# Projection rows in four transfers, fold pairs in islands of two, feed-forward rows a step sooner

**Profile.** How to read it: one execution, slowest core, us unless ns; L and a number is a source line. 1 busy time by engine, 2 the same in 40 slices (tenths; PEclk the granted TensorE clock), 3 DMA queues, 4 the chain that set the end, 5 groups by cost and what they waited for, 6 DMA issues and landing times. The chain is left out here.

```text
span 1962.8 us, 36613 instructions
## 1 busy us (share of the span) xinstructions
PE 1882.3 (96%) x14096; PEld 1613.8 (82%) x14096; DVE 1045.7 (53%) x2015; ACT 671.8 (34%) x1356; POOL 557.3 (28%) x546
## 2 busy tenths in 40 slices
PE   4989999999999999999999999599999999999999
PEld 3868888888988888898888889478877788888887
DVE  6624555455455545545554554468879963333322
ACT  2234444444444444444444444221111241111111
POOL 3015335434533543453354344331111100000000
PEclk9999999999999999999999999899999999999999
DMA  6323223222322322233232224623334040101010
GB/s 222 133 90 82 88 63 107 76 72 88 97 86 64 107 76 71 88 97 86 64 107 77 70 89 129 182 73 97 96 93 123 17 166 22 43 16 49 2 41 22
DMA packets 166581, 165.65 MB, mean 84 GB/s; under 512 B 8640, under 2 KB 123840, under 8 KB 166528
## 3 DMA queue, kind: packets, MB, share of 16 engines
q1 hardware_dynamic: 162096, 156.27, 26.3%
q10 hardware_dynamic: 4432, 8.65, 1.2%
HBM read 131.08 MB, written 33.82 MB: 84 GB/s over the span
## 5 line engine op out<-in xcount | busy, mean ns | idle before, releaser
L485 POOL TENSOR_TENSOR x_prob<-x_prob,x_share 128x256 f32<-128x256 f32 x256 | 157.5, 615 | 634.4 <-DVE x_share L652 627.3
L82 PE MATMUL x_ps<-w_cT_hi,w_space_hi 128*128 128x258 f32 x1024 | 299.8, 293 | 5.7 <-DVE w_space_lo L676 5.7
L83 PE MATMUL x_ps<-w_cT_lo,w_space_hi 128*128 128x258 f32 x1024 | 290.9, 284 | 0.0
L84 PE MATMUL x_ps<-w_cT_hi,w_space_lo 128*128 128x258 f32 x1024 | 289.3, 283 | 0.0
L676 DVE TENSOR_TENSOR w_space_lo<-x_ps,w_space_hi 128x512 fp32r<-128x512 f32 x256 | 164.6, 686 | 124.2 <-ACT w_space_hi L775 91.6
L669 DVE COPY x_mix<-x_ps 128x512 f32<-128x512 f32 x256 | 176.1, 688 | 85.4 <-PE x_ps L84 84.0
L82 PE MATMUL x_ps<-x_pT_hi,x_cn_hi 128*128 128x512 f32 x512 | 211.3, 413 | 1.5 <-DVE x_mix L669 1.5
L82 PEld LDWEIGHTS x_ps<-w_cT_hi,w_space_hi 128*128 128x128 f32 x1024 | 194.4, 190 | 12.7 <-DVE w_space_lo L676 8.8
L764 ACT ACTIVATE x_prob<-x_ps,x_negmax 128x257 f32<-128x257 f32 x256 | 121.9, 476 | 241.2 <-DVE x_negmax L647 241.2
L84 PE MATMUL x_ps<-x_pT_hi,x_cn_lo 128*128 128x512 f32 x512 | 201.4, 393 | 0.0
L83 PE MATMUL x_ps<-x_pT_lo,x_cn_hi 128*128 128x512 f32 x512 | 199.9, 390 | 0.0
(11 more groups left out here) (205 smaller groups left out, 3552.3 us busy)
## 6 DMA issues: line engine op xcount, KB each, us to landing
e_raw_T<-ctx_T SPq DMA_DIRECT2D x64, 514.0 KB, 4.0
e_raw_n<-ctx_nat SPq DMA_DIRECT2D x64, 512.0 KB, 3.6
q<-q_q ACTq DMA_DIRECT2D x16, 512.0 KB, 2.8
e_q<-q SPq DMA_DIRECT2D x16, 512.0 KB, 4.2
o_hi<-x_o_hi SPq DMA_DIRECT2D x32, 256.0 KB, 2.5
o_lo<-x_o_lo SPq DMA_DIRECT2D x32, 256.0 KB, 3.0
a_oT_hi<-o_hi SPq DMA_DIRECT2D x16, 512.0 KB, 4.4
a_oT_lo<-o_lo SPq DMA_DIRECT2D x16, 512.0 KB, 5.6
```

Of the source, the lines that this page charges most:

```text
L82: pe.matmul(out, lhs[0], rhs[0], start=start, stop=False)
L83: pe.matmul(out, lhs[0], rhs[1], start=False, stop=False)
L84: return pe.matmul(out, lhs[1], rhs[0], start=False, stop=stop)
L485: pool.tensor_tensor(prob[:, i, 0:KT * P], prob[:, i, 0:KT * P], share[:, i:i + 1].to_broadcast([P, KT * P]), ALU.mult)\
```

**Starting point.**

| What | Value |
|---|---|
| Median of three runs | 1963.73 us |
| Profiled execution, its own time | 1964.6 us |
| Span of that execution | 1962.8 us |
| Busy TensorE matmul, VectorE, ScalarE, GpSimd | 96%, 53%, 34%, 28% |
| Mean granted TensorE clock of the core | 0.989 |
| TensorE busy in 0 to 30, 1500 to 1530, 1530 to 1560 us | 3.65, 30.00, 26.48 us |
| First transposes of the normalised rows on TensorE | start 25.19 us |
| Matmuls of a mixing chunk, start to start (207.29 and 207.98 us are three apart) | 0.23 us |
| Sixteen matmuls of the output product, start to start (213.22 and 214.31 us) | 1.09 us |
| Roundings of three turned tiles in a row on ScalarE, the last after the step with the wait of rows 3 | 1447.74, 1464.80, 1489.32 us |
| Longest single wait of TensorE, at the start of `heads_and_mlp`, for the input rows | 15.9 us |

**Task.**

```python
x = x + cross_attention(layernorm(x), ctx)    # layernorm twice, then gamma, beta; 16 heads of 64
x = x + head_attention(layernorm(x))          # per token: softmax(Q) @ (softmax(K)^T V), 16 heads of 32
xn = layernorm(x)
x = x + (silu(xn @ wg.T) * (xn @ wu.T)) @ wd.T   # 512 -> 1536 -> 512, weights int32 / 127
```

**Patch.** Four places are edited. In the projection the first 512 rows come in four transfers, each with a semaphore of its own; VectorE takes the statistics of each as it lands, and waits for the identity, gamma and beta only ahead of the affine step. GpSimd starts its first two weight subtractions after the first scaling of the rows, and the other six after the second. TensorE waits for the low parts of the weights one by one. In the cross attention the folds 0 and 1 follow the last chunk of the third context, 2 and 3 the first chunk of the fourth, 4 and 5 its third. VectorE's order is shifted with them. In the tiles, the first rows of the feed-forward are loaded at the start of step 10 and not at its end; of the eight first weights three (not four) are rounded in step 0, ahead of the exponentials (not behind them), the other five in step 1.

```diff
-def norm_moments(dve, chain, src, stats, moments, shifted, tiles, asked):
+def norm_moments(dve, chain, src, stats, moments, shifted, tiles, asked, loaded=None):
     for i in range(tiles):
+        if loaded:
+            dve.wait_ge(loaded[i], 16)
         ins = dve.bn_stats(stats[:, i, :], src[:, i, :])
...
         ps = s.psum()
+        x_first = [s.sem(f"x_first{i}") for i in range(TT)]
         once, x_loaded, q_stored = s.sem("once"), s.count("x_loaded", 16), [s.count(f"q_stored{m}", 16, 16)
         normed, early = s.count("normed", 1), s.sem("early")
-        DVE_STEPS = 5
+        DVE_STEPS, SCALED = 5, 3
         dve_chain = s.sem("dve_chain")
...
-            load(bass.ds(0, N))
+            for i in range(TT):
+                sp.dma_start(xin[:, i, :], x[i * P:(i + 1) * P, :]).then_inc(x_first[i], 16)
+            sp.sem_inc(x_loaded.sem, 16)
             sp.dma_start(ident[:, :], identity).then_inc(once, 16)
...
                     if t == 0:
+                        if k == 0:
+                            pool.wait_ge(dve_chain, SCALED)
+                        else:
+                            pool.wait_ge(normed.sem, normed.at(0, 1))
                         for n in range(2) if k == 0 else range(2, len(pieces)):
...
             def normalise(t, chain):
-                dve.wait_ge(x_loaded.sem, x_loaded.at(t, 16))
-                norm_moments(dve, chain, xin, stats, moments, shifted, TT, var_ready)
+                if t > 0:
+                    dve.wait_ge(x_loaded.sem, x_loaded.at(t, 16))
+                norm_moments(dve, chain, xin, stats, moments, shifted, TT, var_ready,
+                             x_first if t == 0 else None)
                 dve.wait_ge(rstd_done.sem, rstd_done.at(t, 1))
...
             def split_x(t):
+                if t == 0:
+                    dve.wait_ge(once, 48)
                 for c in range(DC):
...
-            dve.wait_ge(once, 48)
             for t in range(TURNS):
...
                         turn_x(t + 1)
-                    if t == 0 and j % 4 == 0:
-                        pe.wait_ge(weights.lo_done, j + 4)
                     for c in range(DC):
+                        if t == 0 and j % 4 == 0:
+                            pe.wait_ge(weights.lo_done, j + c + 1)
                         if j == 0:
...
                 mix_chunk(t, 2, 2)
+                mix_chunk(t, 2, 3)
                 if more:
                     fold_pair(t, 1, 0)
-                mix_chunk(t, 2, 3)
-                if more:
                     fold_pair(t, 1, 1)
                 for c in range(DC):
                     mix_chunk(t, 3, c)
-                    if more:
+                    if more and c % 2 == 0:
                         fold_pair(t, 1, 2 + c)
+                        fold_pair(t, 1, 3 + c)
                 out_half(t, 0)
...
                         keep_last(t)
-                    if more:
-                        low_fold(t, 1, 2 + c)
-                    else:
+                    if more and c > 0:
+                        low_fold(t, 1, 1 + c)
+                    elif not more:
                         w_low(dve, range(2 * c + 1, 2 * c + 3, 2))
+                if more:
+                    low_fold(t, 1, 5)
                 low_out(t, 0)
...
             down_pieces(count)
-        FIRST, RING = gate_up_at[0], len(raw)
+        FIRST, RING, SOON = gate_up_at[0], len(raw), 3
         LATER = {k: range(a, b) for k, (a, b) in enumerate(((8, 10), (10, 16), (16, 22), (22, 28), (28, 34), (34, 36)))}
...
             def step(t, i):
+                if tile_of(t, i) == 10:
+                    for done in x2_stored:
+                        sp.wait_ge(done.sem, done.at(1, 0))
+                    load_rows(m_xn, 0, m_x_loaded)
                 if there(t, i + 2) and i >= 0:
...
                 if tile_of(t, i) == 10:
-                    for done in x2_stored:
-                        sp.wait_ge(done.sem, done.at(1, 0))
-                    load_rows(m_xn, 0, m_x_loaded)
                     load_w(range(FIRST, FIRST + RING))
...
                 if tile_of(t, i) in (0, 1):
-                    first_low(range(FIRST // 2 * i, FIRST // 2 * (i + 1)))
+                    first_low(range(0, SOON) if i == 0 else range(SOON, FIRST))
                 if tile_of(t, i) == 12:
...
                     high_rows(0, 0, XT)
+                if tile_of(t, i) in (0, 1):
+                    first_high(range(0, SOON) if i == 0 else range(SOON, FIRST))
                 if there(t, i - 1):
...
                             high_rows(0, 2 if src is ks else 3, XT)
-                if tile_of(t, i) in (0, 1):
-                    first_high(range(FIRST // 2 * i, FIRST // 2 * (i + 1)))
```

**Forecast.** TensorE, busy 96% of the span, was taken as the bound, so time comes only from where it stands still: 8 (opening) + 4.5 (cross attention) + 6.5 (tile 10) + 1 (weights) = 20 us, giving 1944 us, between 1938 and 1953.

**Outcome.** The kernel now needs 1.4% less time.

The changed kernel takes 1936.21 us (median of four runs, 1935.26 to 1939.2) against 1963.22 us (four runs) beside it: a ratio of 0.9862, with a 95% interval of 0.985 to 0.9873, or 27 us less. The forecast was 1944 us with a range from 1938 to 1953, so the direction was right and the gain too small. The span of the profiled execution falls from 1962.8 to 1933.5 us.

A forecast was written before the change was run, and what follows sets the result against it.

The forecast's parts named there:

- the opening: Start of the kernel: earlier statistics (2.5 us) and scalings clear of GpSimd (1.9 + 3.8 us) gain 8 us, all on the path.
- the price of an island: Cross attention: 0.2 us left for the two changes of shape; three islands fewer save about 0.5 us a turn.
- sixteen small ones: Cross attention, fold to fold: sixteen small matmuls taken as 1.09 of the 2.68 us, estimated by the output product.
- The border at the output product: Cross attention: the output product now directly follows the last mixed chunk and reads its copy; 0.2 us charged.
- The rival way to a slower kernel: Cross attention: VectorE's low part before a copy holds TensorE some 2 us in each of 15 turns: 1978 us; slower 0.02.
- The long step of the tiles: Tile 10: VectorE stands 7.91 us for the feed-forward's rows; a load one step sooner gains 6.5 us.
- The first weights: Tiles, steps 0 and 1: rounding the first weights earlier lets the later roundings pass, gaining 1 us.

**Why the gain was larger than forecast.**

**Where the time went.** The kernel gained 27.0 us by its medians (1963.22 to 1936.21 us) where the forecast had 20. By the key steps of the traces it gained about 28.5 us: 12.5 in the cross attention (15 turns of 67.85 us where they had 68.68; 0.9 us more of that stage, half of it given back by the first tile, was not traced), 7.5 in one step of the tiles (24.52 to 17.06 us), 2.8 in the three steps from the first to the fourth tile (53.33 to 50.51), and 5.7 in the opening. The forecast had 4.5, 6.5, 1 and 8. The main cause of the gain beyond the forecast is the price of an island, a group of folds between mixing chunks: 0.4 us and not 0.2.

**The step that failed: the price of an island.** The forecast took the 2.68 us from fold to fold, subtracted six mixing matmuls at 0.23 us and "sixteen small ones" at 1.09 us, a figure taken from the output product, and was left with 0.2 us (for three islands it wrote about 0.5, where three times 0.2 is 0.6). These lines of the kernel before show what the 1.09 us were:

```profile
210.66 0.39 PE L84 MATMUL x_ps<-x_pT_hi,x_cn_lo 128*128 128x512 f32 x1
...
212.07 1.09 PE L588 MATMUL x_ps<-x_mix,e_wv 128*64 128x128 f32 x16
213.00 0.39 PE L595 MATMUL x_ps<-x_last_p,x_last_v 128*64 128x128 f32 x4
213.22 1.04 PE L588 MATMUL x_ps<-x_mix,e_wv 128*64 128x128 f32 x16
214.09 0.39 PE L595 MATMUL x_ps<-x_last_p,x_last_v 128*64 128x128 f32 x4
214.31 1.04 PE L588 MATMUL x_ps<-x_mix,e_wv 128*64 128x128 f32 x16
```

From 213.22 to 214.31 us there are twenty matmuls, not sixteen; sixteen take 0.87 us (213.22 to 214.09). With that figure the same subtraction gives 2.68 - 1.38 - 0.87 = 0.43 us an island. The trace after says nearly the same in another way: a fold behind a fold takes 0.90 us, a fold by itself 1.09, and the steps into and out of an island are 0.08 and 0.11 us over the pace, 0.4 us in all. With the islands' edit alone the kernel took 1951.13 us against 1965.25 beside it, a ratio of 0.9929 (0.9916 to 0.9943), and its turn was 67.85 us, so the gain is this part's own.

**The border at the output product gave nothing.** The forecast counted three islands fewer, less 0.2 us for a wait of the output product for the copy of the last mixed chunk. Three islands went, but the third had stood ahead of the output product. There the change took out a fold and brought in a wait: from the last mixed matmul to the second group of the output product passed 2.56 us (210.66 to 213.22), now 1.66 (204.24 to 205.90), and the difference is the 0.90 us that the fold costs elsewhere. So that border gave nothing, and the two other islands, of 0.4 us each, make the 0.83 us of the turn. The first group of the output product takes 1.12 us where it took 0.93: the wait of 0.2 us that the forecast charged is there, as VectorE's copy of that chunk runs from 204.67 to 205.36 us.

**The rival way to a slower kernel did not come about.** The forecast feared that VectorE's copy of a chunk, taken behind a fold's subtraction, would hold TensorE up by some 2 us a turn. The copy does stand there, but TensorE has two folds and a chunk to do meanwhile, and its chunks follow at the pace of 0.23 us. In a kernel with the six folds in two groups of three, the second ahead of the output product, copies behind subtractions did cost 0.2 and 0.4 us a turn. When VectorE took two of these copies sooner, the turn fell from 67.61 to 67.01 us; this kernel, with GpSimd's last four weight subtractions also moved back, took 1921.1 us.

**The long step of the tiles: right in its mechanism, a little small.** VectorE had waited for the feed-forward's rows; issued a step sooner, they are there, and with that edit alone the long step fell from 24.52 to 17.06 us. The whole 7.46 us come back; the forecast put it at 6.5 and gave no working for that figure. TensorE's listed wait in this step is 4.5 us (the other listed one, 0.8 us, lies near 1548 us, outside it). Most of the rest is the clock. Once TensorE had stood for 4.5 us, its next twelve products took 5.28 us (1474.80 to 1480.08), 0.43 us from start to start where 0.23 is the pace, so 2.5 us more. The granted clock there, the last number but two of this row of the kernel before, is 0.50, the 1.2 GHz level:

```profile
1475.00:1480.00 5.00, 5.00 (x12) 3.82 (x13) 4.90 (x8) 0.00 (x0) 0.00 (x0) 0.50 1.14 313
```

In the changed kernel, where TensorE does not stand, the clock reads 1.00 through the whole step.

**The first weights: undersized.** ScalarE's roundings of the weights, four in each of the first two steps of the tiles, had stood ahead of the rounding of the next turned tile. With that edit alone the three steps took 50.37 us for 53.33. TensorE's waits in that stretch of the kernel before (2.3 us and 0.3 us) said nearly this; the forecast of 1 us did not use them.

**The opening: right at its first step, short at the next.** The forecast of 8 us held for the first transposes (25.19 to 17.24 us). But it took all of it to be on the path, and by the second transposes 5.7 us were left. GpSimd's work was moved, not removed. It fell on VectorE's next subtraction, which took 4.99 us for 2.49, and TensorE got its first operands in pieces. Before, the first six intervals between TensorE's products were of 0.42 us or more (30.43 to 33.13 us) and the later ones mostly of 0.23; now the first twelve are (22.83 to 28.89).

With the last four of GpSimd's subtractions held back behind VectorE's, VectorE took 2.48 us again, which shows the cause of the longer subtraction. That this is the whole loss is not shown. Most of the slow intervals are those of TensorE's lower clock: in a second profile of the changed kernel the granted clock reads 0.50 from 25 to 31 us, behind a pause of TensorE for VectorE's subtraction, while its products start 0.43 us apart. In the first profile and in that of the kernel before, the row reads 1.00 over products of the same spacing, so there the spacing alone says it. How many intervals are slow changes from execution to execution, 7 to 15 in six executions with this opening and 0 to 9 in four with the old one, and the second transposes start between 38.66 and 40.97 us in the six and between 44.42 and 46.05 us in the four. So single executions do not price this term to better than some 2 us.

The Trainium skill, in "SBUF — State Buffer", section "SBUF: two separate sides", says that VectorE and GpSimd share a pair of SBUF ports, and that an instruction locks it for its whole length, on VectorE's side when it runs in a two-port mode, or when it has two SBUF inputs and GpSimd's reads SBUF. The traces agree with the second case: the subtraction of two SBUF operands suffers (4.99 for 2.49 us). The scaling, which has one, suffers too (5.68 for 1.92 us); whether it runs in such a mode no run here shows. The affine step, which reads PSUM, does not: a single one takes 0.81 us beside GpSimd's subtractions and 0.80 us in the next turn, without them.

**What to carry to other kernels.**

Before a duration is borrowed from a neighbouring group of instructions, count what lies between its two starts; four uncounted matmuls halved the price of an island here. Work that is moved off one critical step has to land on a step where the engine it disturbs is not critical, or it only changes which instruction is slow. When TensorE has stood still, look at the granted clock and the spacing of its next matmuls: the wait of 4.5 us in the tiles cost 7.0 us. When fewer changes of form give less than their price, look for a step of 0.1 to 0.3 us over the pace in front of a matmul: copies that were late by that much did not appear among the listed waits, and taking two of them sooner on VectorE brought back 0.6 us a turn.

**What the runs showed of the hardware.**

A pair of 64-row float32 matmuls is cheaper than two on whole rows: two folds in a row take 1.99 us on 64 rows, and 3.49 us in a kernel whose fold matmuls contract all 128, so 0.75 us less a fold.

The 0.4 us of an island (a group of folds between mixing chunks) are three pieces: 0.08 us on the way in, 0.11 us on the way out, and 0.2 us within the first fold (1.09 against 0.90 us). The way in vanishes when the folds use all rows. The Trainium skill, in "TensorEngine Tiling (Array Packing)", section "Tiling Modes", says that a change of the tiling mode drains TensorE; the way in agrees, with 0.08 us. The way out stays with whole rows (0.32 for 0.34 us), so it goes rather with the change from plain float32 to rounded operands, or with the start behind it; no run here tells these two apart.

VectorE's statistics (2.47 us beside GpSimd's subtractions, 2.48 without) were not slowed by GpSimd, though they read SBUF.

TensorE's granted clock fell while it stood for 4.5 us in the tiles and read 0.50 until 1480 us; in those 5.3 us of work it did what takes 2.8 us at 1.00.
